# Turned mask copies for self and cross attention, some exponential units primed by ScalarE, and a new order

**Trace summary.** One profiled execution on the slowest core, in us unless ns is written; L12 is line 12 of the kernel. 1 busy time (PEld: TensorE's weight loads), 2 busy tenths in 40 slices (PEclk: granted clock), 3 DMA queues, 4 the chain that ended last, 5 costly groups with the idle time before them and its releaser, 6 DMA issues.

```text
span 2342.3 us, 50407 instructions
## 1 busy us (share of the span) xinstructions
PE 2227.5 (95%) x18071; PEld 1699.2 (73%) x18071; DVE 1675.2 (72%) x4061; ACT 1267.8 (54%) x2647; POOL 523.5 (22%) x1120
## 2 busy tenths in 40 slices
PE   7899999999999999999999999999999999999967
PEld 4677777777786777877767777877777677777644
DVE  6678687777768778586776878687767777687442
ACT  3454556575565547546464655456474654645522
POOL 4222122231112222121212322122231211222100
PEclk9899999999999999999999999999999999999987
DMA  7412122231222133212122431222233121122110
GB/s 227 125 51 64 48 77 68 79 97 50 75 57 62 41 92 87 66 48 79 38 61 58 113 88 43 55 65 66 66 84 82 53 69 42 52 62 56 30 29 12
DMA packets 164246, 159.19 MB, mean 68 GB/s; under 512 B 17824, under 2 KB 162720, under 8 KB 162976
## 3 DMA queue, kind: packets, MB, share of 16 engines
q1 hardware_dynamic: 164000, 155.97, 24.4%
HBM read 35.71 MB, written 4.19 MB: 17 GB/s over the span
## 4 chain that ended last, share of the span: by engine, by line
PE 63%; issue 19%; DVE 6%; POOL 4%; POOLq 2%; DMA 2%; ACT 2%; DVEq 1%; SPq 1%; ACTq 0%
PE bank L1321 14%; PE bank L1311 11%; PE bank L1409 8%; PE bank L1351 8%; PE bank L1384 7%; PE bank L1376 3%; PE bank L1302 3%; DVE neg_max L1189 2%; PE bank L1528 2%; PE bank L1347 2%; SPq L706 1%; POOL rstd L802 1%; POOL resid L812 1%; PE bank L1558 1%; PE bank L1379 1%
## 5 line engine op out<-in xcount | busy, mean ns | idle before, releaser
L958 ACT ACTIVATE probs<-bank 128x512 f32<-128x512 f32 (+1 forms) x1280 | 644.6, 584 | 238.8 <-PE bank L1384 193.9
L1189 DVE TENSOR_REDUCE neg_max<-bank 128x2 f32<-128x512 f32 (+1 forms) x1054 | 634.0, 658 | 107.8 <-PE bank L1351 102.3
L1321 PE MATMUL bank<-par,hidden_t 128*128 128x256 f32 x1792 | 419.5, 384 | 5.6 <-ACT hidden_t L893 2.9
L1321 PEld LDWEIGHTS bank<-par,hidden_t 128*128 128x128 f32 x1792 | 335.1, 192 | 59.5 <-ACT hidden_t L893 6.2
L1384 PE MATMUL bank<-query_stack,key_stack 99*128 99x256 bf16 x2048 | 345.1, 275 | 6.9 <-DMA query_stack<-max_rows 4.8
L1351 PE MATMUL bank<-key_stack,query_stack 96*128 96x256 bf16 x2048 | 318.1, 279 | 20.7 <-issue 11.3
L1311 PE MATMUL bank<-tok_t,par 128*128 128x256 f32 x1408 | 333.5, 386 | 4.5 <-ACT tok_t L893 3.1
L1311 PEld LDWEIGHTS bank<-tok_t,par 128*128 128x128 f32 x1408 | 261.6, 193 | 42.4 <-ACT tok_t L893 6.2
L1351 PEld LDWEIGHTS bank<-key_stack,query_stack 96*128 96x128 bf16 x2048 | 196.9, 99 | 103.7 <-issue 35.9
L1409 PE MATMUL bank<-probs,values 128*17 128x256 f32 x4096 | 259.6, 385 | 1.0 <-ACT probs L958 0.6
L1384 PEld LDWEIGHTS bank<-query_stack,key_stack 99*128 99x128 bf16 x2048 | 194.4, 98 | 64.6 <-DMA query_stack<-max_rows 12.0
(11 more groups left out here) (172 smaller groups left out, 3405.4 us busy)
## 6 DMA issues: line engine op xcount, KB each, us to landing
query_stack<-query_pieces SPq DMA_DIRECT2D x480, 128.0 KB, 2.4
key_stack<-key_pieces SPq DMA_DIRECT2D x384, 128.0 KB, 2.4
tok_t<-in_x_features SPq DMA_DIRECT2D x16, 256.0 KB, 2.7
m_in<-in_mask_self SPq DMA_DIRECT2D x16, 256.0 KB, 3.5
x_in<-in_x SPq DMA_DIRECT2D x16, 256.0 KB, 3.0
c_in<-in_ctx SPq DMA_DIRECT2D x16, 256.0 KB, 3.1
ctx_t<-in_ctx_features SPq DMA_DIRECT2D x16, 256.0 KB, 2.9
m_in<-in_mask_cross SPq DMA_DIRECT2D x16, 256.0 KB, 3.2
```

The source lines that it names most:

```text
L958: a_.activation(probs[:, n % PROB_BUFS, k, :, 0:width(l)], bank[:, :, 0:width(l)], ACT.Exp, scale=SCALE[l]).then_inc(exped, 1)
L1189: v.tensor_reduce(neg_max[:, n % HALVES, t, 2 * (u % 4):2 * (u % 4) + 2], bank[:, :, 0:width(l)], AX.X, ALU.max, negate=True).then_inc(max ...
L1321: last = pe.matmul(bank[:, t, :], src[:, t * P:(t + 1) * P], weight, start=(t == 0 and n == 0), stop=(n == len(parts) - 1), skip_group_che ...
```

**Timings so far.**

| what | value |
|---|---|
| median of 3 runs | 2344.01 us (2342.96 to 2345.2) |
| the profiled execution's own time | 2344.41 us |
| span of its profile | 2342.3 us |
| mean granted TensorE clock | 0.980 |
| matmuls / weight loads on PE | 18071 / 18071 |
| PE, DVE, ACT, POOL busy | 2227.5, 1675.2, 1267.8, 523.5 us |

**Computes.**

```python
energy = jnp.einsum('nqhd,nkhd->nhqk', q, k)
energy = jnp.where(mask == 0, jnp.float32(-1e+20), energy)
attn = jax.nn.softmax(energy / jnp.sqrt(jnp.float32(E)), axis=-1)
out = jnp.einsum('nhqk,nkhd->nqhd', attn, v).reshape(N, Sq, E)
```

**Modification.** A new step `maskt` stands once for self and once for cross in each batch's chain, just ahead of `max0`. In it PE turns the batch's mask (four matmuls of 128 columns into one bank) and ACT copies it into one of two buffers neg_turned. An exponential half that PE masks now uses this copy, with one matmul of 512 columns. With the copy at hand, ACT can prime exponential units of self and cross too. neg_self and neg_cross shrink from three to two buffers, with new waits for it in `negative`.

All tables are new. Units by table, before and after (of 128 in each row's layer and kind):

| layer, kind | masked by PE | primed by ACT | added or capped by DVE |
|---|---|---|---|
| self max | 61, 54 | 29, 27 | 38, 47 |
| cross max | 46, 49 | 48, 38 | 34, 41 |
| l2 max | 47, 45 | 40, 28 | 41, 55 |
| self exp | 128, 108 | 0, 20 | - |
| cross exp | 128, 123 | 0, 5 | - |
| l2 exp | 87, 84 | 5, 7 | 36, 37 |

ORDER goes from 4063 to 4098 steps (32 maskt and 3 more primings). Steps common to both keep their sequence within 4 places on average; the far moves are loads. At the start: par6 stood ahead of self.qcopy2 of batch 1 (places 76 and 78), and stands behind it after (75 and 71); par2 and par7 stood 14 places apart and stand 4 apart; par4 and par3 stood at places 156 and 202 and stand at 215 and 217; row_l3 stood 4 places behind columns_l3 and stands 24 behind; batch 2's self.loadxt goes from place 107 to 38.

```diff
--- before.py
+++ after.py
...
 BAND = P + WINDOW_HALF
+HAS_MASK = ("self", "cross", "l2")
 MASKED = -float(2 ** 66)
...
 MIXES = 4
+MASKS = 2
...
+    ("self", "exp"): (
+        "10000000 00000100 00000000 00000000 11001000 10010000 10000000 01000001 "
+        "00000000 00001000 00001111 00001000 00000101 00000000 10000000 00100000"),
+    ("cross", "exp"): (
+        "00000000 10000000 00000000 00000000 00000000 00000000 00000000 00000000 "
+        "00000000 00000000 00000000 10000000 00000000 00000000 11000000 10000000"),
...
 PRIMES = (
-    "self.pre0 self.pre2 self.pre1 self.pre3 self.pre4 self.pre6 self.pre5 self.pre7 cross.pre0 cross.pre2 "
-    "cross.pre1 cross.pre3 cross.pre4 cross.pre5 cross.pre7 cross.pre6 l2.pre0 l2.pre1 l2.pre2 l2.pre3 l2.pre4 "
-    "l2.pre5 l2.pre7 l2.pre6 l2.prx0 l2.prx1 "
+    "self.pre1 self.pre3 self.pre4 self.pre6 self.pre5 self.pre7 self.prx0 self.prx3 self.prx1 self.prx2 "
+    "self.prx4 self.prx5 self.prx7 self.prx6 cross.pre0 cross.pre2 cross.pre1 cross.pre3 cross.pre4 cross.pre5 "
+    "cross.pre7 cross.pre6 cross.prx0 cross.prx1 l2.pre0 l2.pre1 l2.pre2 l2.pre3 l2.pre4 l2.pre5 l2.pre7 "
+    "l2.pre6 l2.prx0 l2.prx1 l2.prx3 "
 )
...
 NORMED = ("ctxlnb", "lnb", "ln3b", "lnqb", "rmsb")
-THROUGH_WORK = TURNS + ("q", "keys", "v", "mix0", "mix1", "outT", "proj", "hid0", "hid1", "hid2", "hid3", "hid_out",
+THROUGH_WORK = TURNS + ("maskt", "q", "keys", "v", "mix0", "mix1", "outT", "proj", "hid0", "hid1", "hid2", "hid3", "hid_out",
                         "gate", "mean", "turn0", "turn1", "fold", "wo_self", "wo_cross", "columns_l1", "columns_l3",
...
 WORK_NO = Numbers(lambda l, step: step in THROUGH_WORK)
-FIRST_MASKED, FIRST_ADDED = {}, {}
+FIRST_MASKED, FIRST_ADDED, FIRST_EXP = {}, {}, {}
 for _key in SCHEDULE:
...
         (FIRST_ADDED if added(_key) else FIRST_MASKED).setdefault(_key[:2], _key)
+    if _key[2][:3] == "exp" and primer(_key) is None:
+        FIRST_EXP.setdefault(_key[:2], _key)
 PRIME_NO = Numbers(lambda l, step: step[:3] in ("pre", "prx"))
...
 EXP_NO = Numbers(lambda l, step: step[:3] == "exp")
+MASKT_NO = Numbers(lambda l, step: step == "maskt")
 CAP_NO = Numbers(lambda l, step: step[:3] == "exp", lambda key: capped(key))
...
 
-        neg = {l: each(f"neg_{l}", [P, T, S], BF16) for l in ("self", "cross")}
-        neg["l2"] = [neg_band] * SLOTS
+        neg = {l: each(f"neg_{l}", [P, T, S], BF16, n=MASKS) for l in ("self", "cross")}
+        neg_turned = each("neg_turned", [P, T, S], BF16, n=MASKS)
         tok_t = each("tok_t", [P, C, S])
...
 
+        def mask_for_max(b, l):
+            return neg_band if l == "l2" else neg[l][b % MASKS]
+
+        def mask_for_exp(b, l):
+            return neg_band if l == "l2" else neg_turned[MASKT_NO.place[b, l, "maskt"] % MASKS]
+
         def twice(ap, n):
...
             def with_bias(dst, src, bias):
...
 
-            def negative(dst, n):
+            def negative(b, l, n):
+                if b >= MASKS:
+                    pool.wait_ge(maxed, T * max(MAX_NO.upto((b - MASKS, l, f"max{u}")) for u in range(H // 2)))
+                    wait_full_work(pool, (b - MASKS, l, "maskt"))
                 pool.wait_ge(m_loaded, 16 * n)
-                g.tensor_scalar(dst[:], m_in[:], 0, MASKED, ALU.is_equal, ALU.mult).then_inc(negs, 1)
+                g.tensor_scalar(neg[l][b % MASKS][:], m_in[:], 0, MASKED, ALU.is_equal, ALU.mult).then_inc(negs, 1)
 
             def run(keys):
...
                             pool.wait_ge(weighed, WEIGH_NO.upto((b - SLOTS, "l3", "weigh3")))
-                        negative(neg["self"][s], 2 * b + 1)
+                        negative(b, "self", 2 * b + 1)
                         pool.wait_ge(x_loaded, 16 * (b + 1))
...
                     elif step == "negc":
-                        negative(neg["cross"][s], 2 * b + 2)
+                        negative(b, "cross", 2 * b + 2)
                     elif step == "values":
...
             def prime(key):
...
                 b, l, step = key
+                masked = mask_for_max(b, l) if step[:3] == "pre" else mask_for_exp(b, l)
                 if l == "l2":
-                    masked = neg_band
                     if b < SLOTS:
                         act.wait_ge(band_ready, 1)
+                elif step[:3] == "prx":
+                    wait_taken(act, (b, l, "maskt"))
                 else:
-                    masked = neg[l][b % SLOTS]
                     act.wait_ge(negs, NEG_NO.upto((b, "self", "inputs" if l == "self" else "negc")))
...
                         take(key, tok_t[s][:])
+                    elif step == "maskt":
+                        bank, taken = wait_full_work(act, key)
+                        a_.copy(mask_for_exp(b, l)[:], bank[:]).then_inc(taken, 1)
                     elif step == "ctxnT":
...
                                     last = v.tensor_tensor_reduce(bank[:, i, 0:k], bank[:, i, 0:k],
-                                                                  neg[l][s][:, t, 0:k], -1.0, LARGEST, ALU.add,
+                                                                  mask_for_max(b, l)[:, t, 0:k], -1.0, LARGEST, ALU.add,
                                                                   ALU.min, neg_max[:, n % HALVES, t, h:h + 1])
...
                                 dve.wait_ge(exped, T * EXP_NO.place[key] + k + 1)
-                                v.scalar_tensor_tensor(out=p[:, k, :, 0:n], in0=twice(neg["l2"][s][:, k, 0:n], n),
+                                v.scalar_tensor_tensor(out=p[:, k, :, 0:n], in0=twice(neg_band[:, k, 0:n], n),
                                                        scalar=-MASKED, in1=p[:, k, :, 0:n], op0=ALU.add,
...
                 queries, keys = query_buffer(b, l), key_buffer(b, l)
-                fresh = l not in neg or added(key)
-                masked = neg[l][b % SLOTS] if not fresh and primer(key) is None else None
+                fresh = l not in HAS_MASK or added(key)
+                masked = mask_for_max(b, l) if not fresh and primer(key) is None else None
                 n = width(l)
...
                     pe.wait_ge(max_placed[n % 2], 16 * (n // 2 + 1))
+                if l in ("self", "cross") and key == FIRST_EXP.get((b, l)):
+                    wait_taken(pe, (b, l, "maskt"))
                 queries, keys = query_buffer(b, l), key_buffer(b, l)
-                fresh = l not in neg or capped(key)
-                masked = neg[l][b % SLOTS] if not fresh and primer(key) is None else None
+                fresh = l not in HAS_MASK or capped(key)
+                masked = mask_for_exp(b, l) if not fresh and primer(key) is None else None
                 n = width(l)
...
                     bank, filled = unit_to_fill(pe, key, k)
-                    if masked is not None and l == "l2":
+                    if masked is not None:
                         pe.matmul(bank[:, :, 0:n], ident_b[:], twice(masked[:, k, 0:n], n), start=True, stop=False,
                                   skip_group_check=True)
-                    elif masked is not None:
-                        for t in range(T):
-                            pe.matmul(bank[:, :, t * P:(t + 1) * P], masked[:, t, k * P:(k + 1) * P],
-                                      twice(ident_b[:], P), start=(t == 0), stop=False, skip_group_check=True)
                     if l == "l2":
...
                                          queries[0:MAX_ROWS, h, columns(l, k)],
-                                         start=l not in neg and i == 0, stop=i == 1, skip_group_check=True)
+                                         start=l not in HAS_MASK and i == 0, stop=i == 1, skip_group_check=True)
                     last.then_inc(filled, 1)
+
+            def turn_mask(key):
+
+                b, l, step = key
+                pe.wait_ge(negs, NEG_NO.upto((b, "self", "inputs" if l == "self" else "negc")))
+                bank, filled = wait_free_work(pe, key)
+                for k in range(T):
+                    for t in range(T):
+                        last = pe.matmul(bank[:, k, t * P:(t + 1) * P],
+                                         mask_for_max(b, l)[:, t, k * P:(k + 1) * P], ident_b[:],
+                                         start=k == 0 and t == 0, stop=True, skip_group_check=True)
+                last.then_inc(filled, 1)
 
             def weigh(key):
...
                         last.then_inc(filled, 1)
+                    elif step == "maskt":
+                        turn_mask(key)
                     elif step == "ctxnT":
...
```

More of the change, by code:

```diff
@@ L116 @@
     "self.loadxt self.ksplit self.kcopy0 self.kcopy1 self.kcopy2 self.q self.qsplit self.qcopy0 self.qcopy1 "
[3 rows of a table removed]
-    "self.mix0 self.outT self.proj self.ln self.lnb self.lnT cross.q cross.qsplit cross.qcopy0 cross.qcopy1 "
[15 rows of a table removed]
[3 rows of a table added]
+    "self.values self.mix1 self.mix0 self.outT self.proj self.ln self.lnb self.lnT cross.q cross.qsplit "
[16 rows of a table added]
 )
```

(21 more changed lines are left out.)

101 lines of the change are left out of this document (41 added, 60 removed), and 37 rows, old and new, of the table CHAIN.

**Forecast.** The matrix engine (PE) was taken as the bound from 120 to 2240 us. From 2344.4 us, less 8.4 of PE work, plus 2 for ACT, less 6 at the start: 2332 us, range 2321 to 2347.

**After the run.** New time over old: 0.9914, so faster.

The changed kernel takes 2320.48 us (median of 4 runs, 2320.28 to 2325.61) beside 2343.49 us for the kernel before: a ratio of 0.9914, 95% interval 0.9885 to 0.9942. The gain is real and is 16 to 23 us, where 12 were forecast.

The account below looks back on a forecast made before the run.

Parts of the forecast that it names:

- PE work, -8.4: Matrix engine, mid-run: merging -0.9, primed exponentials -11.0, maxima -1.8, band units -1.7, turnings +7.0; in sum 8.4 us less.
- merging two mask matmuls: Masked self and cross exponential halves on PE: one 512-column matmul for two saves 0.9 us, between 0 and 2.
- ACT, +2: ACT's new priming and mask copies, 24.4 us more work, mostly hidden behind PE: 2 us lost, bounds 0 and 16.
- the sign of being wrong: PE idle from 120 to 2240 us, expected near 55; going over 70 would show the forecast wrong.
- Rival (a): Saved PE work returns as idle at 82 new copies, start gains nothing: about 2344 to 2352 us; chance 0.18.
- rival (b): PE waits 0.5 us for a free bank at each of 32 + 25 places: 2358 us; chance 0.10.
- The start, -6: New order of loads at the start: 6 us gained, taken as half; bounds 11.9 gained and 3 lost.
- the 11.9 us: Upper bound of the start's gain: waits of 4.7, 2.2 and 2.1 us plus 2.9 at half rate.
- 4.7 + 2.9: Ahead of batch 1's self maxima: PE's stall of 4.7 us plus 2.9 us from half rate on restarting.
- rival (c): The two new load pairs at the start stall PE, the rest as forecast: 2341 us; chance 0.13.
- The middle, order 0 with 6 either way: Mid-run steps move 4 places on average, so the new order was taken as 0, with 6 us either way.
- The end, 0: Batch 15's steps at the end are the same and nearly in the same places: 0 us.

Follow-up runs that it names:

- e10: Kernel before with the new mask scheme: 32 turnings and one 512-column mask matmul for two, its order and tables kept: 2347.97 us, ratio 1.0026.
- e5: Kernel before with one step moved, the 1408 KB load par6 behind batch 1's last self query copy: 2335.38 us, ratio 0.9976.
- e9: Changed kernel with the load par3 moved behind the query copies of batch 1's cross attention: 2321.33 us, ratio 0.9922 to the kernel before.
- e3: Changed kernel with the old step sequence up to batch 0's first l1 maximum, near 194 us: 2335.18 us, ratio 0.9972 to the kernel before.
- e4: Changed kernel with the old step sequence from about 1785 us to the end: 2340.38 us, ratio 0.9989 to the kernel before.
- after_again: The changed kernel measured once more later, nothing altered: 2324.32 us, ratio 0.9941 to the kernel before.
- e1: Kernel before's sequence with all new tables, the new mask scheme and 32 turnings: 2403.76 us, ratio 1.0264 to the kernel before.
- e11: Kernel before's sequence with the new tables of maxima and band layer, no turnings, self and cross exponentials unprimed: 2386.47 us, ratio 1.0179.
- e12: The changed kernel's sequence with the old tables and without turnings: 2369.06 us, ratio 1.0121 to the kernel before.

**Why the prediction was right in sign and short in size.**

**PE work, -8.4: right, as far as the runs resolve it.** The aligned traces give -7.2 by my estimate. e10 measured the turnings (+7.0 - 1.1 forecast, +6 measured, 2 to 10 by the interval). That merging two mask matmuls brings nearly nothing is read in PE's timeline after, a masked self exponential of two halves in 0.44 us each:

```profile
1004.91 0.38 PE L1402 MATMUL bank<-neg_turned,ident_b 128*128 128x512 bf16 x1
1005.13 0.38 PE L1410 MATMUL bank<-query_stack,key_stack 99*128 99x256 bf16 x2
1005.35 0.38 PE L1402 MATMUL bank<-neg_turned,ident_b 128*128 128x512 bf16 x1
```

The Trainium skill ("TensorE: Matmul & The Clock Gate", section "Wait — 56ns, not 53.3ns?") gives about 2.5 ns as a fixed cost of a matmul at the full clock. One matmul fewer in 462 halves would by that page be an estimated 1.2 us; the undisturbed masked halves take 440.8 ns from start to start before (mean of 337) and 438.9 after (mean of 300), 1.9 ns less, so the trace agrees within a nanosecond.

**ACT, +2: right in size, and at the start.** ACT is busy 19.9 us longer (24.4 forecast) and DVE 6.6. PE's waits for a priming copy add up to 5.1 us, where they were 1.4. The two long ones, in PE's timeline after:

```profile
34.43 1.04 PE L1410 MATMUL bank<-query_stack,key_stack 99*128 99x256 bf16 x4 [2.50 <-ACT bank L968]
84.95 1.84 PE L1379 MATMUL bank<-key_stack,query_stack 96*128 96x256 bf16 x8 [2.18 <-ACT bank L968]
```

The first stands ahead of a primed exponential unit, which before did not have. At the second before waited 1.38 us; after, ACT copies the turned mask out just ahead of the priming copy. In the middle PE's idle time did not grow (53.7 us, where over 70 was the sign of being wrong). Rival (a), work given back, and rival (b), waits for banks, are both out.

**The start, -6: right, with some luck in the half.** The three waits in the 11.9 us, 4.71, 2.23 and 2.11, are gone after, and e5 shows the 4.7 + 2.9 at par6 as 7.3 us on the spot. The 5.4 us that the prediction read for the query copies was the median of two, one of 2.6 us issued before the load and one of 8.2 behind it; the second is what PE waited for. Of the two new pairs of loads, par2 and par7 made no stall: batch 1's maxima start at 48.72 us without a wait and the ten microseconds from 50 run at the full clock. The pair par4 and par3 did, 3.57 us and 5.1 with the clock by e9, so rival (c)'s mechanism is real, in one of two places. 11.9 less 5.1 is near the 6 that was taken, but the 6 was a half of the bound and not worked out from the pairs. Aligned, before and after show some 5 us of gain in the first 200 us beyond PE work, in both traces of after. e3's 10.5 us is no second measure of it, since its old start is worse than before's.

The Trainium skill ("DMA: Bandwidth & Descriptors", section "Queues, rings and completion order") has each DMA engine take its descriptors in ring order, and a completion count lands only behind that engine's earlier writes. For the query copy the traces agree: in before the load issued at 42.30 us lands after 8.4 us and the copy issued at 42.95 after 8.2, just behind it, and the query copies behind the two loads of after took 7.1 us, against 2.4 over the whole run. Not every small copy pays for the whole load, though: in e10 a key copy issued at 44.14 us, behind the same load, lands after 6.7 us, at 50.8, three microseconds ahead of the load's 53.8.

**The middle, order 0 with 6 either way: the step that failed.** I argued that steps move 4 places on average, so nothing changes. The lead grows from 11.9 to 23.9 us behind 1767 us, some 10 us beyond PE work. Seven traces with the new order and tables show such a late gain and e5 and e10 with the old ones do not, and e4 loses 17 us by the old sequence in that stretch alone. The crossed runs show why the argument was wrong, and the waits for priming copies in them by which way: which engine applies a unit's mask decides when ACT, DVE and banks are wanted, and the place of neighbouring steps decides if they are free. A change to both can't be priced as the sum of one and the other: I had 0 for the order, and the new order came out at +29 with the old tables; the tables under the old order came out at +44, where PE work alone says -3.5. The bound of 6 us was set by nothing in the rows. That the sum came out near all the same is because the two halves fit each other, which no term of it held.

**The end, 0: right.** 102 us and 37 us of idle, both times.

**What stays open.** Which single waits between 1800 and 2130 us went (they are many, of about a microsecond; half-rate time from 120 to 2200 us is 20.5 us before, 13.7 after, 17.1 in after_again, and part of that differs from run to run); and the part of the losses of e1, e11 and e12 that is placement of priming steps.

**What to carry to other kernels.**

Where the bound engine idles 2 to 3% under a sequence written out by hand, price its removed and added work by start-to-start times: that gave 8.4 us here, beside 7.2 from the aligned traces. But treat a new sequence that comes with a new assignment of work to engines as one design with a gain or loss of its own, of the size of the idle and half-rate time there is to win or double (here 54.5 and 20.5 us in the middle), and put that in the range. And test a part of a fitted design, such as its first 200 us, only against the kernel it came from: put into the other one it measures the misfit too (e3: 10.5 us, for a start worth 5). A large load belongs behind, not ahead of, the small copies that a matmul waits for; this one move gave 4.9 us of 2340.

**What the runs showed of the hardware.**

A wait can cost more than its length. Where the stall of 4.71 us is taken away (e5), PE is 7.3 us ahead ten microseconds later, and where the one of 3.57 us shrinks by 2.8 (e9), the lead moves by 5.1: in both a stretch at the lower clock behind the stall goes as well. The granted clock over ten microseconds is 0.67 with the first stall and 1.00 in e5. Over the whole first 120 us it does not get better for it (0.89 in before, 0.84 in e5, 0.87 in after), so the half rate behind one stall can't simply be added to its price.

It happens in mid-run too. From 1830 to 1845 us in the kernel before PE is idle 2.6 of 15 us, in waits of 0.75 and 1.87 us, and the granted clock of that stretch is 0.77, so nearly half of it ran at the lower of the two levels. Summed over the middle, that is 20.5 us of PE at 1.2 GHz in before and 54.6 us in e1, in runs whose clock over the middle reads 1.00 and 0.99: the mean hides it, the windows show it.

A small copy issued behind a large load can take as long as the load. The 128 KB query copy behind the load of 1408 KB landed 7.4 to 11.3 us after its issue in five traces, 0.3 to 0.5 us behind the load each time, and after 2.9 us where it was issued ahead of it. A key copy issued a microsecond later in e10 landed three microseconds before the load, so it is not so for every copy.
